# Reordering vector and GpSimd work between the batches of a gated-attention and soft-mixture kernel

### What does this kernel compute?

```python
def reference(x, ctx, Wi_w, Wi_b, Wf_w, Wf_b, gn_w, gn_b, ln_gamma, ln_beta, mu, scale, w1, b1, w2, b2):
    # x, ctx: (8, 256, 256) f32.  x = x + xattn(layernorm(x), ctx, ctx); x = x + ffn(layernorm(x))
def xattn(q, k, v):                       # 8 heads of 32
    gate_in = concat([q, k, v], -1)
    itilde = gate_in @ Wi_w.T + Wi_b; ftilde = gate_in @ Wf_w.T + Wf_b
    csum = cumsum(log_sigmoid(ftilde))
    Dtilde = where(tril, csum[:, None] - csum[None, :], -inf) + itilde[None, :]
    max_d = max(Dtilde, -1); D = exp(Dtilde - max_d)
    C = (qh @ kh.T) * D / sqrt(32)
    H = (C @ vh) / (maximum(abs(sum(C, -1)), exp(-max_d)) + 1e-6)
    return layernorm_per_head(H) * gn_w + gn_b
def ffn(x):                               # soft mixture: 16 experts x 16 slots, hidden 64
    xn = layernorm(x) * ln_gamma + ln_beta
    logits = (l2norm(xn) * scale) @ l2norm(mu)       # 256 tokens x 256 slots
    dispatch = softmax(logits, tokens); combine = softmax(logits, slots)
    h = gelu(dispatch.T @ xn @ w1 + b1)
    return combine @ (h @ w2 + b2)
```

### What was edited?

On GpSimd the bias additions (`residual`) of batches 0 to 7 are placed anew: two in each of the first three batches of the loop, those of batches 6 and 7 behind `x1_sb` in place of `xn_sb`; `centre(4)` and `centre(7)` come earlier, and `ev` of batches 4 to 7 comes behind `head_rs`. On VectorE `head_means` of batches 4 to 7 each come one place earlier, with `head_means(4)` ahead of the first multiply of batch 2; in the last batch `lnorm(3)` comes ahead of the second multiply. On ScalarE `mu_squares` comes behind two copies. The functions themselves are the same.

```diff
--- before.py
+++ after.py
@@ -508,40 +508,37 @@
             pool.wait_ge(vec_in, 16 * NVEC)
             recon_weight()
             centre(1)
-            residual(0)
-            residual(1)
             centre(2)
             for b in range(NB):
                 pool.wait_ge(s_ps, NC * b + NC)
-                if b + 2 < NB and b != 2:
+                if b < 2:
                     ev(b + 2)
-                if b == 0:
-                    residual(2)
-                    centre(3)
-                if b == 1:
-                    pool.wait_ge(row_step, 13)
-                    residual(3)
+                    residual(2 * b)
+                    if b == 0:
+                        centre(3)
+                    residual(2 * b + 1)
+                    if b == 1:
+                        split_rows(1)
+                        centre(4)
+                if b == 2:
+                    centre(5)
                     residual(4)
-                    split_rows(1)
-                if b == 2:
-                    centre(4)
-                    centre(5)
+                    residual(5)
+                    head_rs(0)
                     ev(4)
-                    head_rs(0)
                     pool.wait_ge(x1_sb, 1)
                     centre(6)
-                    residual(5)
+                    centre(7)
                 if b >= 3:
                     head_rs(b - 2)
+                    if b + 2 < NB:
+                        ev(b + 2)
                     lnrs(b - 3)
+                    if b < 5:
+                        pool.wait_ge(x1_sb, b - 1)
+                        residual(b + 3)
                 if 4 <= b < NB - 1:
                     norm(b - 4)
-                if 3 <= b < 6:
-                    pool.wait_ge(xn_sb, NC * (b - 2))
-                    if b == 4:
-                        centre(7)
-                    else:
-                        residual(6 if b == 3 else 7)
 
             def dnorm(b):
                 pool.wait_ge(edt_step, b + 1)
@@ -621,9 +618,8 @@
 
             softplus(0)
             for t in range(10, 14):
-                if t == 12:
-                    mu_squares()
                 qk_copy(t)
+            mu_squares()
             token_rows(0)
 
             def decay(v, half):
@@ -1476,14 +1472,12 @@
                 if b == 1:
                     gate_rows_b(1)
                 if b == 2:
-                    head_means(4)
+                    head_means(5)
                 if b >= 3:
                     post_b(b - 3)
-                if 4 <= b < NB - 1:
+                if b >= 4:
                     lnorm(b - 4)
                 cmul(NC * b + 1)
-                if b == NB - 1:
-                    lnorm(b - 4)
                 if b == 0:
                     qf(0)
                     head_means(2)
@@ -1492,7 +1486,7 @@
                     gate_rows_c(1)
                 if b == 2:
                     token_cols(1)
-                    head_means(5)
+                    head_means(6)
                 if b >= 2:
                     post_a(b - 2)
                 if b >= 3:
@@ -1501,8 +1495,10 @@
                     qf(b + 1)
                 if b == 0:
                     unit_mu()
-                if 2 <= b < 4:
-                    head_means(b + 4)
+                if b == 1:
+                    head_means(4)
+                if b == 2:
+                    head_means(7)
             post_a(NB - 2)
             post_b(NB - 3)
             lnorm(NB - 4)
```

### What did one profiled run look like?

The page is one execution under the profiler, slowest core; times in us unless marked ns, Lnnn a source line. Parts: engine busy times, 40 slices in busy tenths (PEclk is TensorE's granted clock), DMA queues, the critical chain, the costliest instruction groups (busy, mean ns, idle before and its releaser), DMA issues.

```text
span 174.2 us, 4470 instructions
## 1 busy us (share of the span) xinstructions
PE 161.3 (93%) x1651; PEld 119.4 (69%) x1651; DVE 135.7 (78%) x344; ACT 96.0 (55%) x247; POOL 92.6 (53%) x134
## 2 busy tenths in 40 slices
PE   6989899998999988999999999999999988799992
PEld 2456576564757655667678787888999878477681
DVE  6579997999969999799997898998965733446552
ACT  8836853545665551456756579989697672200000
POOL 5464448997879693848883895597333600000000
PEclk9999999999999997599999999999999999999999
DMA  3899584000020000000000650000000000003324
GB/s 122 255 302 340 135 182 81 3 9 4 25 36 16 9 4 8 0 5 5 4 0 4 150 93 0 6 0 0 0 0 4 2 0 4 0 13 112 120 99 142
DMA packets 14102, 9.97 MB, mean 57 GB/s; under 512 B 5481, under 2 KB 14065, under 8 KB 14081
## 3 DMA queue, kind: packets, MB, share of 16 engines
q1 hardware_dynamic: 14080, 9.69, 20.7%
HBM read 7.39 MB, written 2.10 MB: 54 GB/s over the span
## 4 chain that ended last, share of the span: by engine, by line
PE 55%; DVE 21%; POOL 5%; ACT 5%; issue 4%; DMA 4%; SPq 4%; ACTq 0%; DVEq 0%; POOLq 0%
PE PS L1177 8%; PE PS L1054 7%; PE PS L915 4%; PE PS L1165 4%; PE PS L1006 4%; PE PS L878 4%; POOL SM L475 3%; PE PS L963 3%; PE PS L980 3%; PE PS L880 3%; PE PS L942 3%; PE PS L1148 2%; DMA X<-in_x 2%; DVE Q L1232 2%; PE PS L1040 2%
## 5 line engine op out<-in xcount | busy, mean ns | idle before, releaser
L475 POOL TENSOR_TENSOR SM<-SM,neghalf 128x16 f32<-128x16 f32 x8 | 23.3, 2908 | 6.2 <-DVE SM L1377 6.1
L634 ACT ACTIVATE W<-PS 128x512 f32<-128x512 f32 x16 | 9.6, 598 | 11.4 <-PE PS L880 11.2
L1006 PE MATMUL PS<-MU,QKT 128*128 128x256 f32 x64 | 15.3, 382 | 0.1
L1177 PE MATMUL PS<-QKT,VE 128*128 128x256 f32 x64 | 14.6, 384 | 0.0
L634 ACT ACTIVATE D<-PS 128x512 f32<-128x512 f32 x16 | 9.4, 596 | 9.3 <-PE PS L880 6.4
L915 PE MATMUL PS<-QKT 32*128 32x128 f32 x256 | 12.1, 306 | 1.9 <-DVE D L1355 1.6
L1177 PEld LDWEIGHTS PS<-QKT,VE 128*128 128x128 f32 x64 | 11.9, 190 | 2.7 <-DVE QKT L1556 1.2
L915 PEld LDWEIGHTS PS<-QKT 32*128 32x128 f32 x256 | 9.0, 193 | 6.5 <-issue 2.3
L549 POOL TENSOR_SCALAR QKT<-QKT,DR 128x256 f32<-128x256 f32 x14 | 7.8, 569 | 10.3 <-DVE DR L1435 10.2
L1566 DVE SCALAR_TENSOR_TENSOR QKT<-PS,RCI,Q 128x256 f32<-128x256 f32 x16 | 7.0, 479 | 7.9 <-PE PS L1177 7.9
L1006 PEld LDWEIGHTS PS<-MU,QKT 128*128 128x128 f32 x64 | 11.8, 190 | 1.7 <-issue 0.3
(11 more groups left out here) (196 smaller groups left out, 432.5 us busy)
## 6 DMA issues: line engine op xcount, KB each, us to landing
X<-in_x SPq DMA_DIRECT2D x8, 256.0 KB, 3.9
C<-in_ctx SPq DMA_DIRECT2D x16, 128.0 KB, 3.6
W<-in_L_ffn_w SPq DMA_DIRECT2D x4, 512.0 KB, 8.1
out<-QKT SPq DMA_DIRECT2D x7, 256.0 KB, 2.1
MROW<-MHL SPq DMA_DIRECT2D x18, 4.0 KB
MU<-in_L_ffn_mu SPq DMA_DIRECT2D x1, 256.0 KB, 5.5
GROW<-GHL SPq DMA_DIRECT2D x16, 6.0 KB
B2R<-in_L_ffn_b SPq DMA_DIRECT2D x16, 16.0 KB, 1.8
```

Of the source, the lines that this page charges most:

```text
L475: pool.tensor_tensor(SM[:, u, 4], SM[:, u, 3], neghalf[:], ALU.pow).then_inc(gn_rs, 1)
L634: act.activation(DEC[b % 2][:, c, half:H:2, :], PS[:, arg_bank(v, half), :].rearrange("p (h i) -> p h i", h=HPC), ACT.Exp).then_inc(dec_sb, 1)
L1006: mm = pe.matmul(PS[:, 1, c * ES:(c + 1) * ES], XNT[:, b % 2, k, c * P:(c + 1) * P], MU[:, k], start=(k == 0), stop=(k == DC - 1))
L1177: mm = pe.matmul(PS[:, 4 + b % 2, c * D:(c + 1) * D], ECT[:, b, k, c * P:(c + 1) * P], SO[:, b % 4, k], start=(k == 0), stop=(k == EC - 1))
```

### How long did it take before?

| what | value |
|---|---|
| time, median of 3 runs | 173.81 us (173.80 to 175.87) |
| the profiled execution | 175.87 us, its span 174.2 us |
| PE / VectorE / ScalarE / GpSimd busy | 161.3 / 135.7 / 96.0 / 92.6 us |
| chain that ended last | PE 55%, VectorE 21%, GpSimd 5%, ScalarE 5%, issue 4%, DMA 4% |
| granted TensorE clock, 64 to 68, 68 to 72, 72 to 76 us | 0.88, 0.50, 0.76 of full speed |
| VectorE, head means of batch 7: start, start of the multiply behind them | 63.69, 64.83 us |

### What was expected?

The loop was taken as bound by VectorE to 66.1 us, PE to 93.5 us, then VectorE with ScalarE and GpSimd to 112.6 us. Sum: 173.8 - 0.3 - 0.8 = 172.7 us, range 170.6 to 174.4.

### Did it help?

The edit cost 1.0% of the run time.

| | before | changed |
|---|---|---|
| median of 5 runs | 173.81 us | 175.85 us |
| range | 173.66 to 175.87 | 175.30 to 176.91 |
| ratio to before | | 1.0101, 95% interval 1.0063 to 1.0138 |
| VectorE busy in the profile | 135.7 us | 139.5 us |
| PE busy in the profile | 161.3 us | 159.7 us |

The changed kernel is 1% slower; 0.6% faster was forecast. The two spans are the same 174.2 us only because the profile shown of before is of its slowest execution, in which TensorE's clock was cut between 64 and 76 us (0.88, 0.50, 0.76 of full speed); most of its other executions had spans of 170.5 to 172.9 us with a mean clock of 0.99 to 1.00.

A forecast was written before the change was run, and what follows sets the result against it.

The forecast's parts named there:

- No work is removed; what counts is whether moved work falls into idle time on VectorE: Premise for the whole attention loop: the change only moves work, and gains where that work lands in VectorE's idle time.
- The GpSimd term: Before 66 us, additions and a centring delay GpSimd's head scaling from 53.88 to 54.7 us; VectorE's normalization slips 0.8 us.
- TensorE leading from 66 us and carrying the gain of 0.3 us on: PE bounds the loop from 66.1 to 93.5 us and passes on the net 0.3 us gained before it.
- First move: Batch 7's head means leave 63.69 us; one set goes into VectorE's 1.19 us wait before batch 2's multiply; gain 1.1 us.
- Second move: Last batch: the norm's final step, 0.87 us, goes into VectorE's 1.11 us wait for PE before the multiply; 0.8 us gained.
- The square of mu: Moved into ScalarE idle time; claimed to be worth nothing.
- The way to the slower side: Late head scaling and `ev(4)` delay PE, and the 66 to 74 us slow clock is usual: 175.5 us; no separate chance given.

### Why was the prediction wrong?

**The main cause.** GpSimd's bias additions were moved beside VectorE operations that are held up while an addition runs. With the additions cut to 8 of 256 columns, and every wait and the order kept, the changed kernel fell from 175.85 to 171.53 us, while the kernel before fell only from 173.51 (its median in those runs) to 171.68 us with the same cut. The additions cost 4.3 us in the new order and 1.8 us in the old. The difference, 2.5 us, covers the whole slowdown of 2.0 us (173.81 to 175.85 us). It lies in two places. Early, three gate-row operations at 40 to 44 us went from 1.75 to 3.85 us together and a pair of head-means operations from 0.24 to 2.15 us. Late, the norm steps of the first two batches went from 0.88 to 1.89 us each, because the additions of batches 6 and 7 now wait for the sum ahead of the norm and no longer for its end. With the early order taken back alone the kernel took 174.19 us, with the late wait put back alone 174.94 us.

**"No work is removed; what counts is whether moved work falls into idle time on VectorE": this is the step that failed.** It took durations as fixed and looked at VectorE's idle time alone, so the sum had no term for what an addition does to the VectorE operation beside it. VectorE's same 344 instructions took 3.8 us longer in total (135.7 to 139.5 us), and with the additions cut small this difference was gone (133.7 us in the old order, 133.6 us in the new).

**The GpSimd term, a head scaling 0.8 us late: wrong in kind.** The forecast counted the additions as a queue ahead of the head scaling, for which VectorE would then wait. In the trace the head scaling started at 56.95 us and had waited 1.11 us for VectorE, and VectorE's own wait for its result was 0.43 us as before; the queue cost nothing, as VectorE had been held up first. The forecast saw 0.3 us gained by the ninth multiply. Counted from the first multiply it was 0.75 us later (36.35 against 35.60 us).

**TensorE leading from 66 us and carrying the gain of 0.3 us on: wrong.** In the changed kernel the chain of waits is VectorE's from 65.6 to 84.8 us, with the lengthened norm steps on it. With the late wait put back and these steps short, the stretch from the ninth to the 16th multiply took 26.50 instead of 27.89 us. The wait of the old order, which looked like mere lateness (GpSimd idle 3.05 us ahead of an addition), was what kept the two apart.

**First move, the head means into an idle gap, 1.1 us: right.** With the VectorE and ScalarE orders alone and the old GpSimd order, the ninth multiply came 34.55 us after the first instead of 35.60, 1.05 us earlier. That kernel took 172.82 us, 0.6% or some 1.0 us under before; the two moves were to give 1.9 us. The later square of mu, below, takes 0.4 to 0.5 us of the rest, and what takes the other part stays open.

**Second move, the norm step into the wait of the last batch, 0.8 us: right.** Counted from the 15th multiply, which stands ahead of the moved step in either order, the changed kernel took 83.1 us to its end and the kernel before 84.3. With small additions the difference was 0.4 us (83.6 and 84.0). The gain is in the changed kernel too, and was outweighed. Neither move is a gain in every setting: with small additions the new and the old order take the same, 171.53 and 171.68 us, and there the chain of waits in the new order is TensorE's from 25 to 91 us but for short pieces of ScalarE, so that filling VectorE's gaps buys next to nothing.

**The square of mu, worth nothing: wrong by 0.4 to 0.5 us.** TensorE has products that read the square, ahead of those that the first multiply waits for. In the profiles of all five kernels with the later square it waited 0.47 to 0.64 us for it, and in the three without it did not. The first multiply started 2.66 to 2.75 us after VectorE's copy of `TT` with the later square, and 2.25 us after it without. The square alone was not moved in any run, but the wait is on the changed kernel's chain. TensorE in the changed kernel:

```profile
23.15 1.02 PE L816 MATMUL PS<-ones,NRM 128*128 128x1 f32 x8 [0.64 <-ACT NRM L617]
```

**The way to the slower side, 175.5 us with the slow clock as its main part: the number was close, the reason wrong.** The changed kernel's profile has a clock of 1.00 from 64 to 76 us, its four executions with a mean clock of 1.00 still took 175.6 to 176.8 us, and no late GpSimd operation is on its chain between 25 and 96 us.

**The page that bears on it.** By the Trainium skill, SBUF — State Buffer, "Who interferes with whom", a VectorE instruction with two SBUF inputs contends with a GpSimd instruction that reads SBUF. The same page's "Summary: rules for kernel authors" adds that the second one to issue "fully blocks" until the first finishes. The traces agree for the additions: the head-means pair shrank from 2.15 to 0.93 to 0.24 us as two, one and (nearly) no additions stood beside it. They agree also that the multiplies, which read one operand from PSUM, took 1.20 to 1.23 us everywhere. The signs were in the profile of before. An operation with two SBUF inputs (`SM<-SM,TT`, 128x16) took 0.18 us at 79.24 us and 1.18 us at 59.56 us, beside an addition. One with a single SBUF input (`NM<-M`, 32x256) took 0.28 us at 22.69 us and 1.18 us at 43.97 us, beside an addition too.

### What carries over to other kernels?

Before moving GpSimd tensor work, look in the profile for VectorE instructions of one line that take several times as long in some places as in others, and see what GpSimd ran beside them; a move is priced by those, not by the idle time it fills. A wait that seems to leave GpSimd idle may keep it out of VectorE's way: one that let it idle longer made this kernel 0.9 us faster. Put GpSimd tensor operations beside VectorE work that reads PSUM (here the multiplies, 1.20 to 1.23 us in any company). And before moving work into an engine's idle time, see who reads its result: the square of mu filled a gap of ScalarE and made TensorE wait 0.64 us.

### What did the runs show of the hardware that was not expected?

- VectorE operations that stretched beside bias additions, centring or key scaling: scalar_tensor_tensor on two SBUF tensors (0.24 to 2.15 us for a pair of 128x8), tensor_tensor (0.41 to 1.31 for 32x256), the scan (0.68 to 0.99) and a one-input tensor_scalar of 32x256 (0.28 to 1.18). tensor_reduce (0.73 us for a pair) and everything with a PSUM operand did not.
- GpSimd's power operation of 128x16 takes 2.91 us but did not hold VectorE up, though it reads SBUF too: in the changed kernel it ran from 64.47 to 67.38 us, and this VectorE pair with two SBUF inputs took its usual 0.88 us. By the Trainium skill, SBUF — State Buffer, "SBUF: two separate sides", whichever of the two starts first gets the shared ports for the whole instruction; for this operation the measurement is otherwise, and it decides. VectorE in the changed kernel:

```profile
65.36 0.88 DVE L1410 SCALAR_TENSOR_TENSOR QKT<-Q,MV,GAM 128x256 f32<-128x256 f32 x2
```

- TensorE's clock was cut behind stretches in which it had idled, but not behind all of them. In the kernel with GpSimd's new order alone it was busy 0.77 of the 4 us from 72 to 76 us and was then granted 0.50 (1.2 GHz) from 76 to 84 us. In the profile of before it was busy 2.42 of the 4 us from 64 to 68 us, and was granted 0.50 from 68 to 72 us. In the changed kernel it was busy 2.64 of the 4 us from 56 to 60 us, and its clock stayed at 1.00.
